# A graph network's first layer: gate biases on TensorE, row splitting on GpSimd, edge records without stride

**Profile.** The page is one execution under the profiler, slowest core; times in us unless marked ns, Lnnn a source line. Parts: engine busy times, 40 slices in busy tenths (PEclk is TensorE's granted clock), DMA queues, the critical chain, the costliest instruction groups (busy, mean ns, idle before and its releaser), DMA issues. The chain is left out here.

```text
span 5185.7 us, 82749 instructions
## 1 busy us (share of the span) xinstructions
PE 4034.6 (78%) x30748; PEld 2693.4 (52%) x30767; DVE 3058.2 (59%) x6135; ACT 1491.2 (29%) x3024; POOL 2788.1 (54%) x2361
## 2 busy tenths in 40 slices
PE   3888788887887853268886777688978889887888
PEld 2677777777777743234443333444444455544444
DVE  5888777787777785835553233344535555623555
ACT  0334455554554541200000000122214433412332
POOL 3666767677666600046662665366526656615663
PEclk6777888888888876679998888899989999998999
DMA  4344666665665642079995565577845545536776
GB/s 149 116 124 132 193 196 197 196 203 189 197 200 187 198 140 84 29 254 318 316 316 169 186 197 186 186 261 279 291 150 186 185 169 188 181 107 246 256 265 243
DMA packets 611991, 1019.31 MB, mean 197 GB/s; under 512 B 90372, under 2 KB 417056, under 8 KB 611208
## 3 DMA queue, kind: packets, MB, share of 16 engines
q1 hardware_dynamic: 475788, 773.72, 43.7%
q0 software_dynamic: 90848, 199.74, 13.1%
q10 hardware_dynamic: 44956, 40.55, 2.4%
HBM read 736.98 MB, written 276.75 MB: 195 GB/s over the span
## 5 line engine op out<-in xcount | busy, mean ns | idle before, releaser
L871 POOL DMA_INDIRECT x<-p_table,src_i x832 | 1192.2, 1433 | 627.2 <-DVE x L610 337.5
L1388 POOL DMA_INDIRECT rows_b<-x_table,low_src x552 | 581.4, 1053 | 354.0 <-issue 157.8
L1388 POOL DMA_INDIRECT rows_a<-h_table,low_src x412 | 448.0, 1087 | 298.0 <-DVE split_l3b L1671 174.3
L1459 PE MATMUL po_l3b<-mat_l3b,rows_b 128*128 128x512 f32 (+1 forms) x1372 | 584.7, 574 | 29.4 <-DMA mat_l3b<-weights_fwd 20.8
L853 ACT CAST st_cnt<-ps_mat 128x512 bf16<-128x512 f32 (+1 forms) x825 | 446.3, 585 | 490.8 <-PE ps_deg L768 265.6
L783 PE MATMUL ps_mat<-rows_a,hot_s 128*128 128x128 bf16 x4851 | 403.4, 241 | 123.2 <-issue 66.7
L1459 PE MATMUL po_l3a<-mat_l3a,rows_a 128*128 128x512 f32 (+1 forms) x882 | 390.6, 590 | 39.3 <-DMA mat_l3a<-weights_fwd 25.4
L1459 PE MATMUL po_l3c<-mat_l3c,rows_a 128*128 128x512 f32 (+1 forms) x882 | 392.7, 593 | 27.8 <-DMA mat_l3c<-weights_fwd 20.7
L783 PEld LDWEIGHTS ps_mat<-rows_a,hot_s 128*128 128x128 bf16 x4851 | 327.3, 109 | 165.4 <-issue 80.3
L1459 PEld LDWEIGHTS po_l3b<-mat_l3b,rows_b 128*128 128x128 f32 x1372 | 250.0, 202 | 257.4 <-issue 234.3
L1388 POOL DMA_INDIRECT rows_a<-x_table,low_src x276 | 282.3, 1023 | 168.8 <-issue 89.2
(11 more groups left out here) (407 smaller groups left out, 7515.7 us busy)
## 6 DMA issues: line engine op xcount, KB each, us to landing
weights_fwd<-st_wt SPq DMA_DIRECT2D x396, 256.0 KB
mat_l<-counts_fwd SPq DMA_DIRECT2D x112, 896.0 KB
mat_l3a<-weights_fwd SPq DMA_DIRECT2D x56, 1792.0 KB
mat_l3c<-weights_fwd SPq DMA_DIRECT2D x56, 1792.0 KB
counts_rev<-st_cnt SPq DMA_DIRECT2D x588, 128.0 KB
rev_l<-counts_rev SPq DMA_DIRECT2D x84, 896.0 KB
mat_l3b<-weights_fwd SPq DMA_DIRECT2D x42, 1792.0 KB
counts_fwd<-st_cnt SPq DMA_DIRECT2D x396, 128.0 KB
```

The lines of the kernel that those rows point to most:

```text
L871: pool.indirect_dma_start(ring[:, j % RING, t * FD:(t + 1) * FD], None, p_table, bass.IndirectOffsetOnAxis(src_i[:, j * TH + t:j * TH + t ...
L1388: pool.indirect_dma_start(ring[:, j % RL, t, :], None, table, bass.IndirectOffsetOnAxis(low_src[:, j * TH + t:j * TH + t + 1].bitcast(U32), 0)
L1459: mm = nc.tensor.matmul(po[:, p % 2, k, 0:nb * P].rearrange("p (d c) -> p d c", c=P), rows[:, s, k * P:(k + 1) * P], cols, start=(s == 0 a ...
```

**Timings so far.**

| what | value |
|---|---|
| time, median of 3 runs | 5172.89 us (5169.32 to 5187.47) |
| time of the profiled execution | 5187.5 us |
| its span | 5185.7 us |
| granted TensorE clock, mean | 0.863 |
| busy: PE / VectorE / ScalarE / GpSimd | 4034.6 / 3058.2 / 1491.2 / 2788.1 us |
| VectorE from 1894.97 to 1946.39 us (edge records) | busy nearly throughout |
| gated update, from its first load to VectorE's last step | 1976.09 to 2209.13 us |

**Task.**

```python
def _L0_gnn_ref(x, edge_index, edge_attr, W1, b1, W2, b2, Wih, bih, Whh, bhh):
    src, dst = (edge_index[0], edge_index[1])
    msg_in = jnp.concatenate([x[src], edge_attr], axis=-1)
    h = jax.nn.relu(msg_in @ W1.T + b1)
    messages = h @ W2.T + b2
    agg = jax.ops.segment_sum(messages, dst, num_segments=x.shape[0])
    gi = agg @ Wih.T + bih
    gh = x @ Whh.T + bhh
    i_r, i_z, i_n = jnp.split(gi, 3, axis=-1)
    h_r, h_z, h_n = jnp.split(gh, 3, axis=-1)
    r = jax.nn.sigmoid(i_r + h_r)
    z = jax.nn.sigmoid(i_z + h_z)
    n = jnp.tanh(i_n + r * h_n)
    return (1.0 - z) * n + z * x
...
x = _layernorm(x + _L0_gnn_ref(x, edge_index, edge_attr_64, ...), axis=-1)
x = _layernorm(x + _L1_gnn_ref(x, ...), axis=-1)
x = _layernorm(x + _L2_gnn_ref(x, ...), axis=-1)
x = _layernorm(x + _L3_gnn_ref(x, ...), axis=-1)
```

**Patch.** The records are computed in plain rows of spare memory (`near_first`, `done_low`, `dst_f`, `src_f`) and only the last step of each column writes into `rec`; GpSimd copies the columns that need no arithmetic, and two short lists. In the gated update the gate biases become matrix products of one partition (a row of ones times the bias row) added into the same PSUM bank; GpSimd scales and splits the rows behind VectorE's normalization; the buffer of the gates is double, and VectorE reads the products of the next chunk between the tanh's input and its result. The loads at the start come in another order.

```diff
@@ edge records
+                    dve.sem_inc(rec_free, 1)
+                    V.tensor_copy(dst_f, dst_i[:]).then_inc(floats_ready, 1)
+                    V.tensor_copy(src_f, src_i[:]).then_inc(floats_ready, 1)
+                    V.tensor_scalar(near_first, local0[:], float(W), None, ALU.is_lt).then_inc(first_ready, 1)
...
-                    chain.step(V.tensor_scalar(rec[:, :, 3], local0[:], float(W), None, ALU.is_lt))
-                    chain.step(V.tensor_tensor(near_low, near_low, rec[:, :, 3], ALU.mult))
-                    chain.step(V.tensor_copy(rec[:, :, 5], dst_i[:]))
-                    chain.step(V.tensor_copy(rec[:, :, 6], src_i[:]))
-                    chain.step(V.tensor_tensor(step_of, rec[:, :, 5], rec[:, :, 6], ALU.not_equal))
+                    chain.step(V.tensor_tensor(near_low, near_low, near_first, ALU.mult))
+                    chain.step(V.tensor_tensor(step_of, dst_f, src_f, ALU.not_equal))
...
-                        chain.step(V.tensor_scalar(rec[:, :, 5 + q], dst_blk[:], float(low), None, ALU.is_lt))
-                        chain.step(V.tensor_tensor(rec[:, :, 5 + q], rec[:, :, 5 + q], step_of, ALU.mult))
-                        chain.step(V.tensor_tensor(lo, near_low, rec[:, :, 5 + q], ALU.mult))
-                        chain.step(V.tensor_scalar(rec[:, :, 5 + q], rec[:, :, 5 + q], -1.0, 1.0, ALU.mult, ALU.add))
-                        chain.step(V.tensor_tensor(rec[:, :, 5 + q], rec[:, :, 5 + q], placed[:], ALU.mult))
-                        chain.step(V.tensor_tensor(rec[:, :, 5 + q], rec[:, :, 5 + q], lo, ALU.add))
+                        chain.step(V.tensor_scalar(done, dst_blk[:], float(low), None, ALU.is_lt))
+                        chain.step(V.tensor_tensor(done, done, step_of, ALU.mult))
+                        chain.step(V.tensor_tensor(lo, near_low, done, ALU.mult))
+                        chain.step(V.tensor_scalar(done, done, -1.0, 1.0, ALU.mult, ALU.add))
+                        chain.step(V.tensor_tensor(done, done, placed[:], ALU.mult))
+                        chain.step(V.tensor_tensor(done, done, lo, ALU.add))
...
-                    chain.step(V.tensor_copy(low_src[:], src_i[:, 0:low_steps[1] * TH]))
-                    chain.step(V.tensor_copy(low_weight[:], weight[:, 0:low_steps[1] * TH]))
-                    chain.step(V.tensor_copy(rec[:, :, 0].bitcast(I32), src_i[:]))
-                    chain.step(V.tensor_copy(rec[:, :, 1].bitcast(I32), dst_i[:]))
-                    chain.step(V.tensor_copy(rec[:, :, 2], dst_i[:]))
-                    chain.step(V.tensor_copy(rec[:, :, 4], src_i[:]))
-                    chain.step(V.tensor_copy(rec[:, :, 7], weight[:]))
-                    for q in (3, 5, 6):
-                        chain.step(V.scalar_tensor_tensor(out=rec[:, :, q], in0=rec[:, :, q], scalar=FAR, in1=rec[:, :, 2],
+                    for q, done in ((5, done_low[0]), (6, done_low[1])):
+                        chain.step(V.scalar_tensor_tensor(out=rec[:, :, q], in0=done, scalar=FAR, in1=dst_f,
...
+                    pool.wait_ge(rec_free, 1)
+                    G.tensor_copy(rec[:, :, 0].bitcast(I32), src_i[:]).then_inc(rec_cols, 1)
+                    G.tensor_copy(rec[:, :, 1].bitcast(I32), dst_i[:]).then_inc(rec_cols, 1)
+                    G.tensor_copy(rec[:, :, 7], weight[:]).then_inc(rec_cols, 1)
+                    G.tensor_copy(low_src[:], src_i[:, 0:low_steps[1] * TH]).then_inc(rec_cols, 1)
+                    G.tensor_copy(low_weight[:], weight[:, 0:low_steps[1] * TH]).then_inc(rec_cols, 1)
@@ gated update: buffers, TensorE
-            y2 = sb("y_gru", [P, 2, CB, FD], F32, c)
-            t1 = sb("t1_gru", [P, CB, 4 * FD], F32, c)
+            y = sb("y_gru", [P, CB, FD], F32, c)
+            t2 = sb("t2_gru", [P, 2, CB, 4 * FD], F32, c)
+            scaled = sb("scaled_gru", [P, CB, FD], F32, c)
...
+                            terms = terms + [(ones[0:1, :], gru_bias[0:1, cols])]
@@ gated update: ScalarE's sigmoid
-                        act.wait_ge(act_in, at + 1)
+                        act.wait_ge(conv_read, (ch + 1) * CB)
                         nc.scalar.activation(t1[:, :, 0:2 * FD], t1[:, :, 0:2 * FD], ACT.Sigmoid).then_inc(act_out, 1)
@@ gated update: GpSimd
+                        pool.wait_ge(norm_done, ch + 1)
+                        chain.step(G.tensor_tensor(scaled[:], x[:, js, :], per_row(dis1[:, js], FD), ALU.mult))
+                        for q in range(2):
+                            chain.step(G.tensor_copy(planes[:, q, js, :], scaled[:]))
+                            chain.step(G.tensor_tensor(scaled[:], scaled[:], planes[:, q, js, :], ALU.subtract))
+                        G.tensor_copy(planes[:, 2, js, :], scaled[:]).then_inc(rows_ready, 1)
+                        pool.wait_ge(rows_ready, ch + 1)
@@ gated update: loads
-                    sp.dma_start(x[:], a["x_nodes"]).then_inc(nodes_in, 16)
+                    load_nodes(0)
+                    load_nodes(1)
                     sp.dma_start(gru_bias[:, 0:3 * FD], a["bih"]).then_inc(again_in, 16)
                     sp.dma_start(gb[:], a["bhh"]).then_inc(again_in, 16)
+                    sp.dma_start(x[:], a["x_nodes"]).then_inc(nodes_in, 16)
                     for ch in range(CHUNKS + 2):
-                        if ch < CHUNKS:
+                        if 2 <= ch < CHUNKS:
+                            load_nodes(ch)
...
@@ gated update: VectorE
+                    take_products(0)
                     for ch in range(CHUNKS):
-                        for b in range(CB):
-                            n = ch * CB + b
-                            dve.wait_ge(conv_done, n + 1)
-                            V.scalar_tensor_tensor(out=t1[:, b, :], in0=bv[:], scalar=indeg[:, n:n + 1],
...
-                        chain.step(V.tensor_tensor(t1[:], t1[:], per_block(gru_bias[:], CB), ALU.add))
...
                         V.tensor_tensor(i_n, i_n, h_n, ALU.add).then_inc(act_in, 1)
+                        if ch + 1 < CHUNKS:
+                            take_products(ch + 1)
                         dve.wait_ge(act_out, at + 2)
...
-                        chain.step(V.tensor_tensor(xc, y, per_row(s_inv, FD), ALU.mult))
-                        chain.step(V.tensor_tensor(y, xc, per_row(dis1[:, js], FD), ALU.mult))
-                        rest = t1[:, :, 0:FD]
-                        chain.step(V.tensor_copy(planes[:, 0, js, :], y))
-                        chain.step(V.tensor_tensor(rest, y, planes[:, 0, js, :], ALU.subtract))
-                        chain.step(V.tensor_copy(planes[:, 1, js, :], rest))
-                        chain.step(V.tensor_tensor(rest, rest, planes[:, 1, js, :], ALU.subtract))
-                        V.tensor_copy(planes[:, 2, js, :], rest).then_inc(rows_ready, 1)
+                        V.tensor_tensor(xc, y[:], per_row(s_inv, FD), ALU.mult).then_inc(norm_done, 1)
```

More of the change, by code:

```diff
@@ L392, in build @@
             group_i = x_room[:, 4 * T:5 * T].bitcast(I32)
+            dst_f, src_f = x_room[:, 5 * T:6 * T], x_room[:, 6 * T:7 * T]
+            near_first, *done_low = [rows_a[:, q * T:(q + 1) * T] for q in range(8, 11)]
             first_low = sb("first_low", [1, low_steps[0]], F32, c)
@@ L440, in build @@
             rec_ready, rec_out = sem("rec_ready"), sem("rec_out")
+            rec_free, floats_ready, first_ready, rec_cols = (sem("rec_free"), sem("floats_ready"), sem("first_ready"),
+                                                             sem("rec_cols"))
             count_ready, counted = sem("count_ready"), sem("counted")
@@ L664, in _ @@
                     chain.step(V.tensor_tensor(near_low, near_low, step_of, ALU.mult))
-                    chain.step(V.tensor_scalar(rec[:, :, 3], local0[:], float(W), None, ALU.is_lt))
-                    chain.step(V.tensor_tensor(near_low, near_low, rec[:, :, 3], ALU.mult))
-                    chain.step(V.tensor_copy(rec[:, :, 5], dst_i[:]))
-                    chain.step(V.tensor_copy(rec[:, :, 6], src_i[:]))
-                    chain.step(V.tensor_tensor(step_of, rec[:, :, 5], rec[:, :, 6], ALU.not_equal))
+                    dve.wait_ge(first_ready, 1)
+                    chain.step(V.tensor_tensor(near_low, near_low, near_first, ALU.mult))
+                    dve.wait_ge(floats_ready, 2)
+                    chain.step(V.tensor_tensor(step_of, dst_f, src_f, ALU.not_equal))
                     for q, low in enumerate(LOWS):
                         n = low_steps[q] * TH
-                        lo = in_steps[q]
-                        chain.step(V.tensor_scalar(rec[:, :, 5 + q], dst_blk[:], float(low), None, ALU.is_lt))
-                        chain.step(V.tensor_tensor(rec[:, :, 5 + q], rec[:, :, 5 + q], step_of, ALU.mult))
-                        chain.step(V.tensor_tensor(lo, near_low, rec[:, :, 5 + q], ALU.mult))
-                        chain.step(V.tensor_scalar(rec[:, :, 5 + q], rec[:, :, 5 + q], -1.0, 1.0, ALU.mult, ALU.add))
```

(98 more changed lines are left out.)

**Effect.** New time over old: 1.017, so slower.

The kernel with the change takes 5267.2 us (median of 9 runs, 5255.28 to 5293.57) against 5183.48 us before (10 runs): the ratio is 1.017, with a 95% interval of 1.0151 to 1.0189. It is slower, where 5131 us was forecast. The span of the profiled execution grows from 5185.7 to 5283.1 us, by 97.4.

The account below looks back on a forecast made before the run. The prediction took VectorE's serial chain to bound both stretches, with TensorE about as long in the gated update. It summed 5172.9 - 11 (edge records) - 31 (gates) to about 5131 us, range 5108 to 5155.

Parts of the forecast that it names:

- Records without stride, 11 us less: Edge records: plain rows and copies moved off VectorE save some 16 us, counted as 11 because GpSimd's copies may hold VectorE up.
- The gain of 16 us: Edge records: what VectorE saves by steps on plain rows and copies moved away, before any hold-up by GpSimd's copies.
- its own terms: Edge records: about sixteen products and sums save 0.63 us each, one-input steps 0.33 each, seven copies about 5.6 us.
- VectorE's own chain of 19.7 us a chunk: Gated update: 30.5 us a chunk without bias addition (3.89) and scale and split (5.96), products filling the tanh wait.
- Load of the features behind stored rows: Gated update: a chunk's feature load waits behind the stored rows of the chunk three before it; no separate size given.
- GpSimd's interference: Gated update: GpSimd's six steps, unpriced, may block VectorE by some 3 us a chunk.
- the 24 that was forecast: Gated update: 24 us a chunk, VectorE's 19.7 plus what TensorE, the buffer wait, loads and GpSimd give back.
- Biases on TensorE, "the biases add 512 columns to 768, so about 20 us": Gated update: TensorE's 12.16 us a chunk at clock 0.67 grows to about 20, as long as VectorE's new chain.
- The rival: Gated update: GpSimd's steps and TensorE's biases stretch chunks to 30 us; only records won, about 5162 us; within 0.5% given 0.16.
- 31 us: Gated update: total gain, 6 x 6.5 = 39 less about 8 for the first two chunks and GpSimd's last split.
- the rest of the sum: Whole kernel: 5172.9 less 11 for the edge records and 31 for the gated update, about 5131 us.

**Why the prediction was wrong.**

The main cause: the gate biases were put on TensorE as products of one partition, each between products over 128 partitions, six changes of height in every block of 128 nodes. Seven blocks are a chunk, and the stage has seven chunks. TensorE's granted clock then stayed at 0.50 (1.2 GHz) throughout the gated update, and the weight load at each change lay open, so a block took 6.05 us and a chunk 42.3 us, against 30.5 before. With the same bias products over 128 partitions (a tile of 1/128 times the replicated bias) a block took 2.19 us and the kernel 5115.5 us; with the three one-row products only moved together, 2.57 us and 5145.4 us; with the change as it is, 5267.2 us. The kernel before, measured beside these, took 5180.9 to 5190.0 us.

Point by point:

- Records without stride, 11 us less: right in the number, by two misses that cancel. They measured 11.4 us less (51.4 to 40.0 us of VectorE's chain). The gain of 16 us was too large, and its own terms add up to more: 10 from the products and sums, 5.6 from the copies, and 2.3 from the seven one-input steps. Thirteen products and sums, not sixteen, fell from 1.65 to 1.02 us; the last steps, which write into the record, kept 1.67. With the seven copies gone and four one-input steps at 0.59 in place of 0.91, that is about 15 us. GpSimd took back under 4, not 5: the first three steps stretched to about 2 us each beside its copies, where such a step takes 0.59 alone.
- VectorE's own chain of 19.7 us a chunk: about right. With the bias products at full height, the chunks that do not wait for TensorE take 20.6 us.
- Load of the features behind stored rows, and GpSimd's interference: seen, and small. With bias products at full height, chunks alternate between 20.6 and 24.4 to 24.9 us, where the longer ones wait for products whose features came late; the mean of 22.6 stands against the 24 that was forecast. GpSimd's six steps, 9.8 us a chunk in all, stretch one of VectorE's additions to 1.70 us against 1.09 alone, and in the shorter chunks one of its products too: 0.6 to 1.2 us, where 3 were put.
- Biases on TensorE, "the biases add 512 columns to 768, so about 20 us": this step failed, as a chunk kept TensorE busy for 42.3 us. It scaled the busy time of the chunk before by columns, and with that took over the clock of before (0.67, as it rises in each chunk) and the overlap of weight loads with products. Neither carried over. The columns alone, at the low clock, are 2.56 us for 768 before, so 4.27 for 1280; the 6.05 measured leave 1.78 us, 0.30 for each of the six changes. At the high clock a change costs 0.18 us: with one product of one partition and 512 columns a block (5143.1 us), so with two changes, a block took 2.56 us against 2.19 at full height. By these numbers, an estimate, of the 3.86 us that a block loses against full height about 2.8 go with the clock (2.09 on columns, 0.7 on the loads) and 1.1 with the open loads at full clock.
- The rival, that GpSimd's steps and TensorE's biases together "stretch the chunk back to 30 us", named the right engine beside a wrong one and put the stretch too low: 42.3 us, and TensorE alone did it. That the kernel would be slower was given 0.04.

The gated update was to give 31 us and cost 110.6 in the profiled execution (233.0 to 343.6 us). With products at full height it takes 190.2 us, 42.8 less than before, so the rest of the sum was on the careful side. Everything but the bias products, with the biases added by VectorE again, is worth 0.9% (5132.0 against 5180.9 us).

The Trainium skill, "GPSIMD Engine Reference" (1. Specifications), says that GpSimd contends with VectorE instructions of two SBUF inputs or in a two-port mode. For two inputs the trace agrees (1.70 us beside GpSimd against 1.09 alone); a conversion of one input was stretched as well (2.05 against 0.59), and no run shows its mode. The Trainium skill, "TensorE: Matmul & The Clock Gate" (Part 1, What's actually happening), says that the array starts throttled and that activity releases it. Here TensorE was recorded as busy for 43.00 of 43 us, and the granted clock stayed at 0.50.

Open: whether it is the open loads themselves or some other trait of the alternation that keeps the clock low. Not every change of height opens a load. Earlier in the kernel, products over 65 partitions, eight in a row, stand ahead of products over 128; in the profile before, the first load over 128 starts at 1303.96 us, 0.11 us ahead of its product, while the last product over 65 still runs. Heights between 1 and 65 were not tried.

**What to carry to other kernels.**

Price added matmuls from rows of the same height and the same order, not by columns times the busy time of others: a product of one partition among full ones costs its columns, two open weight loads (here 0.18 us each at the high clock, 0.30 at the low one), and possibly the clock of the whole stage. Where a row must be added on TensorE, spread it over all partitions if it is replicated there, or put all the one-row products of a block together. Read the granted clock of the stage after such a change before anything else: at 0.50 with TensorE always busy, it is the first suspect.

**What was not expected of the hardware.**

- The granted clock stayed at 0.50 for the 296 us in which TensorE ran without a pause (1975.66 to 2272 us), with three changes to one partition and back in a block; with one change and back it rose to 1.00 while the columns were the same.
- A weight load is hidden under the product before it if both span 128 partitions or both one, and lies open at a change between these two: 0.18 us at the high clock, 0.30 at the low one. From 65 partitions to 128 it is hidden, starting 0.11 us ahead of its product. Three one-row products in a row cost 2.57 us a block, one of 512 columns 2.56.
- GpSimd and VectorE stretch each other: GpSimd's conversion of 128x896 takes 1.73 us beside VectorE's steps of two inputs and 0.93 alone, its subtraction 2.61 and 1.88; VectorE's addition takes 1.70 beside them and 1.09 alone.
